# One conv chunk of a decoder layer: four taps on TensorE, or one projection with the taps applied afterwards

## The diff under test

For chunk 2 alone, TensorE projects x once, unscaled by taps (three matmuls in place of twelve). ScalarE writes the last tap's product plus bias; VectorE adds the other three taps from the same PSUM bank, shifted within each sequence. The Tanh of the chunk then reads the finished sum, behind chunk 3's Tanh, and its product comes behind chunk 3's product.

```diff
-            ... ("conv2", 0), ("silu2", 0), ("row_high", 2), ("xbc2", 0),
-            ("logits", 2), ("conv3", 0), ("split_x", -1), ("top", 2), ("silu3", 0), ("k", 1), ("norm0", 1),
-            ("k_out", 1), ("xbc3", 0), ("z0", 0), ...
+            ... ("conv2", 0), ("silu2", 0), ("row_high", 2), ("taps", 0),
+            ("logits", 2), ("conv3", 0), ("split_x", -1), ("top", 2), ("silu3", 0), ("tanh2", 0), ("k", 1), ("norm0", 1),
+            ("k_out", 1), ("xbc3", 0), ("xbc2", 0), ("z0", 0), ...
...
+            load(tap_w[:, :], conv_wc[:, TAPPED, :])
...
-            act.wait_ge(sem("mixer_w"), 2)
+            act.wait_ge(sem("mixer_w"), 3)
...
                     wait(act, "conv", 4 * g + c + 1)
+                    if c == TAPPED:
+                        act.activation(xbc[:, c, :], front[c % 2][:, :], ACT.Identity, bias=convb_half[:, c:c + 1],
+                                       scale=tap_half[:, TAPS - 1:TAPS]).then_inc(sem("first_tap"), 1)
+                        return
...
+            def tapped_tanh(g, p):
+                wait(act, "taps", (TAPS - 1) * (g + 1))
+                wait(act, "xbc", 4 * g + 1)
+                act.activation(th[TAPPED % 2], xbc[:, TAPPED, :], ACT.Tanh).then_inc(sem("conv_tanh"), 1)
...
+            dve.wait_ge(sem("mixer_w"), 2)
+            tapped = slice(TAPPED * P, (TAPPED + 1) * P)
+            v.tensor_copy(conv_f[:, TAPS - 1, tapped], in_w[:, INNER + TAPPED * P:INNER + (TAPPED + 1) * P]
+                          ).then_inc(sem("mixer_w"), 1)
...
+            v.tensor_scalar(tap_half[:, :], tap_w[:, :], 0.5, None, ALU.mult).then_inc(s, 1)
...
             def silu(c):
                 def run(g, p):
-                    wait(dve, "conv_tanh", 4 * g + c + 1)
+                    wait(dve, "conv_tanh", 4 * g + (1, 2, 4, 3)[c])
...
+            def taps(g, p):
+                wait(dve, "first_tap", g + 1)
+                out_all = xbc[:, TAPPED, :].rearrange("p (t l) -> p t l", t=GT)
+                raw = front[TAPPED % 2][:, :].rearrange("p (t l) -> p t l", t=GT)
+                for n, j in enumerate(range(TAPS - 2, -1, -1)):
+                    late_by = TAPS - 1 - j
+                    wait(dve, "taps", (TAPS - 1) * g + n)
+                    v.scalar_tensor_tensor(out_all[:, :, late_by:L], raw[:, :, 0:L - late_by], tap_half[:, j:j + 1],
+                                           out_all[:, :, late_by:L], ALU.mult, ALU.add).then_inc(sem("taps"), 1)
...
-                    for j in range(TAPS):
+                    if c == TAPPED:
+                        ins = three(ps, conv_hi[:, TAPS - 1, w], conv_lo[:, TAPS - 1, w], x_hi[p][:, :, OFF:OFF + L],
+                                    x_lo[p][:, :, OFF:OFF + L])
+                    for j in range(TAPS if c != TAPPED else 0):
...
             def z_proj(h):
                 def run(g, p):
-                    wait(pe, "conv_tanh", 4 * g + 3 + h)
+                    if h == TAPPED % 2:
+                        wait(pe, "taps", (TAPS - 1) * (g + 1))
+                    wait(pe, "conv_tanh", 4 * g + 3)
```

More of the change, by code:

```diff
@@ L44 @@
 TAPS = 4
+TAPPED = 2
 E, TOPK, FF = 16, 4, 512
@@ L65 @@
 N_CONST = 26
-N_WEIGHTS = 19
-N_SCALED = 8
+N_WEIGHTS = 20
+N_SCALED = 9
 PADS_PLANNED, N_PLAN = 3, 17
@@ L70, with decoder_layer @@
 WORDS = STEPS // WORD
-def decoder_layer(nc, x, xT, ctxT, in_wT, conv_w, conv_b, norm_w, out_wT, dt_bias, a_log, d_param,
+def decoder_layer(nc, x, xT, ctxT, in_wT, conv_w, conv_wc, conv_b, norm_w, out_wT, dt_bias, a_log, d_param,
                   wq, bq, wk, bk, wv, bv, keysT, w1T, b1T, w2T, b2, rwT, rb, out):
@@ L132, in decoder_layer @@
         convb_half = sb("convb_half", [P, 4])
+        tap_w = sb("tap_w", [P, TAPS])
+        tap_half = sb("tap_half", [P, TAPS])
         out_wn = sb("out_wn", [P, 2, D])
@@ L760, in top_exp @@
                                ).then_inc(sem("row_copies"), 1)
-            group_loop(act, {"split_x": split_x, "gate_T_out": gate_T, "x2_T_out": x2_T, "row_high": row_high,
+            group_loop(act, {"split_x": split_x, "tanh2": tapped_tanh, "gate_T_out": gate_T, "x2_T_out": x2_T, "row_high": row_high,
                              "k_out": k_out, "top_exp": top_exp, "x1_T_out": x1_T, "q_out": q_out,
@@ L1102, in positions @@
                 v.tensor_copy(pos[p][:, :], pos_f[:, :]).then_inc(sem("pos"), 1)
-            group_loop(dve, {"dt": group_dt, "xdt": times_dt, "cb_masked": mask_cb, "res1": residual1,
+            group_loop(dve, {"dt": group_dt, "taps": taps, "xdt": times_dt, "cb_masked": mask_cb, "res1": residual1,
                              "norm0": norm0, "v_out": v_out, "neg_max": row_max, "res2": residual2,
@@ L1532, in _ @@
                 down(j, j % ROWS_RING, ex[j - STEPS])
-_INS = ["x", "xT", "ctxT", "in_wT", "conv_w", "conv_b", "norm_w", "out_wT", "dt_bias", "a_log", "d_param",
+_INS = ["x", "xT", "ctxT", "in_wT", "conv_w", "conv_wc", "conv_b", "norm_w", "out_wT", "dt_bias", "a_log", "d_param",
         "wq", "bq", "wk", "bk", "wv", "bv", "keysT", "w1T", "b1T", "w2T", "b2", "rwT", "rb"]
@@ L1552 @@
         x=xx, xT=xx.reshape(TOKENS, D).T, ctxT=cc.transpose(2, 0, 1), in_wT=inw.T,
-        conv_w=cw.reshape(CONV, TAPS).T.reshape(-1), conv_b=cb.reshape(4, P).T, norm_w=nw.reshape(2, P).T,
+        conv_w=cw.reshape(CONV, TAPS).T.reshape(-1), conv_wc=cw.reshape(4, P, TAPS).transpose(1, 0, 2), conv_b=cb.reshape(4, P).T, norm_w=nw.reshape(2, P).T,
         out_wT=ow.T.reshape(2, P, D).transpose(1, 0, 2), dt_bias=dtb, a_log=al, d_param=dp,
```

## The computation

```python
zxbcdt = einsum('bld,ed->ble', x, in_proj_w)
xBC = zxbcdt[..., 256:768]                        # 512 channels = 4 chunks of 128
# depthwise, causal, 4 taps, zeros ahead of each sequence
xBC_c = conv(xBC, conv_w, padding=(3, 0), groups=512)
xBC = silu(xBC_c + conv_b)
x_part, B_part, C_part = split(xBC, [256, 384])   # chunks 0 and 1, chunk 2, chunk 3
```

## Where the time went without the edit

| | |
|---|---|
| median of three runs | 681.75 us |
| profiled execution, its time and its span | 683.18 us, 681.3 us |
| TensorE (PE) busy | 537.7 us, 79% |
| VectorE (DVE) busy | 466.2 us, 68% |
| ScalarE (ACT) busy | 356.8 us, 52% |
| GpSimd (POOL) busy | 407.1 us, 60% |
| mean granted TensorE clock | 0.906 of full speed |

### One profiled run, no edit

The page is one execution under the profiler, slowest core; times in us unless marked ns, Lnnn a source line. Parts: engine busy times, 40 slices in busy tenths (PEclk is TensorE's granted clock), DMA queues, the critical chain, the costliest instruction groups (busy, mean ns, idle before and its releaser), DMA issues.

```text
span 681.3 us, 17490 instructions
## 1 busy us (share of the span) xinstructions
PE 537.7 (79%) x5099; PEld 472.2 (69%) x5100; DVE 466.2 (68%) x1217; ACT 356.8 (52%) x802; POOL 407.1 (60%) x438
## 2 busy tenths in 40 slices
PE   3999999899999999953208999999999999992000
PEld 3878888777777787742107889889899899892000
DVE  1855687687878787873815787787787787782675
ACT  0445565465656565632206667667667667670133
POOL 5233245768686868667762665665565566664564
PEclk9999999899999999975557999999999999997555
DMA  7021122323232322222583322232232223222894
GB/s 259 16 56 57 48 72 75 96 81 100 77 105 73 105 68 82 64 74 78 114 123 75 83 79 65 79 87 71 72 89 72 80 74 85 81 63 65 232 279 136
DMA packets 82581, 62.83 MB, mean 92 GB/s; under 512 B 14506, under 2 KB 72498, under 8 KB 82417
## 3 DMA queue, kind: packets, MB, share of 16 engines
q1 hardware_dynamic: 62498, 39.68, 21.7%
q0 software_dynamic: 9280, 17.08, 8.1%
q10 hardware_dynamic: 10768, 5.66, 3.4%
HBM read 38.99 MB, written 25.46 MB: 95 GB/s over the span
## 4 chain that ended last, share of the span: by engine, by line
PE 53%; DVE 13%; POOL 13%; issue 12%; DMA 5%; ACT 2%; SPq 1%; POOLq 0%; ACTq 0%; DVEq 0%
POOL rows_dram L580 9%; PE bank L1257 8%; PE bank L1258 8%; PE bank L1259 8%; PE bank L1504 6%; PE bank L1503 6%; PE bank L1505 5%; DMA arena<-parts_dram 3%; PE bank L1477 3%; POOL rstd L551 2%; PE bank L1265 2%; PE bank L1507 1%; PE bank L1349 1%; DMA arena<-in_xT_dram 1%; DVE x L966 1%
## 5 line engine op out<-in xcount | busy, mean ns | idle before, releaser
L599 POOL DMA_INDIRECT parts_dram<-arena x160 | 159.5, 997 | 109.6 <-issue 60.5
L776 ACT ACTIVATE arena<-bank,b_s 128x256 f32<-128x256 f32 x320 | 132.5, 465 | 73.1 <-DVE arena L1171 61.6
L580 POOL DMA_INDIRECT rows_dram<-rows,pos x128 | 131.0, 1023 | 60.4 <-issue 35.3
L1503 PE MATMUL bank<-w,arena 128*128 x640 | 122.9, 220 | 1.8 <-DVE arena L1171 1.8
L1504 PE MATMUL bank<-w,arena 128*128 x640 | 122.2, 220 | 0.0
L1505 PE MATMUL bank<-w,arena 128*128 x640 | 121.7, 219 | 0.0
L1257 PE MATMUL bank<-arena,w_hi 128*128 128x256 f16 x320 | 88.3, 276 | 0.4
L1259 PE MATMUL bank<-arena,w_hi 128*128 128x256 f16 x320 | 88.1, 275 | 0.0
L1258 PE MATMUL bank<-arena,w_lo 128*128 128x256 f16 x320 | 88.1, 275 | 0.0
L1180 DVE TENSOR_TENSOR arena<-bank,arena 128x256 f32<-128x256 f32 x80 | 33.9, 424 | 59.6 <-PE bank L1505 59.6
L1503 PEld LDWEIGHTS bank<-w,arena 128*128 128x128 f16 x640 | 62.5, 98 | 6.9 <-issue 4.4
(11 more groups left out here) (223 smaller groups left out, 1322.9 us busy)
## 6 DMA issues: line engine op xcount, KB each, us to landing
arena<-rows_dram SPq DMA_DIRECT2D x80, 130.0 KB, 2.3
arena<-parts_dram SPq DMA_DIRECT2D x32, 256.0 KB, 5.0
w_stage<-in_w1T_dram SPq DMA_DIRECT2D x16, 256.0 KB, 3.8
w_stage<-in_w2T_dram SPq DMA_DIRECT2D x16, 256.0 KB, 3.0
parts_dram<-arena POOLq DMA_INDIRECT x160
arena<-in_xT_dram SPq DMA_DIRECT2D x4, 512.0 KB, 6.9
xT_g<-in_xT_dram SPq DMA_DIRECT2D x8, 256.0 KB, 3.8
arena<-in_x_dram SPq DMA_DIRECT2D x8, 256.0 KB, 3.0
```

The lines of the kernel that those rows point to most:

```text
L580: pool.indirect_dma_start(rows_dram, bass.IndirectOffsetOnAxis(ap=pos[p][:, n:n + 1], axis=0), rows[p][:, t, k, :], None).then_inc(sem(f"r ...
L599: pool.indirect_dma_start(parts_dram, bass.IndirectOffsetOnAxis(ap=dst, axis=0), y_s[b % Y_RING][:, i, :], None, bounds_check=limit, oob_i ...
L776: act.activation(hid[p][:, f, :], hb[:, (f % 2) * STEP:(f % 2 + 1) * STEP], ACT.Gelu, bias=b1_s[:, bass.ds(ex, 1), f:f + 1].rearrange("p e ...
L1503: mm(ps, h[:, f, 1, rows_of_i], w2[:, 0, :], start=(f == 0), stop=False)
```

## Timing with the edit

Run time went up by 1.2%.

The changed kernel took 690.73 us in the median of four runs (687.89 to 691.29), beside 681.7 us for the kernel before, now also in four runs: 9.0 us more by the medians. The ratio over all runs is 1.012, with a 95% interval of 1.0096 to 1.0144, so 8.2 us more (0.012 x 681.7). The profiled execution is the fastest of the four, 687.89 us, while the one of the kernel before, 683.18 us, lies above that kernel's median; so the traces show less of the difference than the times do.

The account below looks back on a forecast made before the run. The prediction took a ring of GpSimd and VectorE to pace the steady iterations, TensorE the first 290 us only apparently. 681.75 + 7.8 (turns) - 3.7 (first iterations) + 0.5 (setup) = 686.4 us; predicted 686.5 us, range 679 to 693 us.

Parts of the forecast that it names:

- the 2.07 us of TensorE: TensorE's iteration: nine fewer matmuls, starts 0.23 us apart, free 2.07 us, which do not set the steady pace.
- a ring of GpSimd and VectorE: Steady iterations: positions, eight row stores, roots, x2 normalisation, VectorE's work and next positions set the pace; grows 1.56 us a turn.
- The price of the taps: VectorE's full stretch: three added operations, each priced like the product of the same shape, 0.69 us; 2.07 us in.
- a wait of 0.51 us that goes: VectorE's stretch, before chunk 2's product: the 0.51 us wait for the Tanh should go, as the taps need no Tanh.
- 1.56 us a turn net: The ring's growth per turn: 2.07 us of taps in, the 0.51 us Tanh wait out.
- the 7.8 us of the sum: Five full turns, iterations 3 to 7, each longer by 1.56 us: +7.8 us.
- The give-back of 3.7 us: First two or three iterations, no rows to send: shorter projection counts, z projections wait for chunk 3's Tanh; about 3.7 us back.
- The setup: Before the iterations: a dependent copy and a small load are added, about 0.5 us.

## Afterwards

### Why the prediction of a slower kernel was right

The prediction was 686.5 us (679 to 693), slower, and the kernel took 690.73 us. The main cause: the three tap operations stand on VectorE in the stretch between the normalisation of x2 and a group's row positions, and this stretch is part of a ring with GpSimd that sets the pace of the steady iterations: GpSimd needs the positions for its row stores and then makes the root that the next normalisation waits for. With the three tap operations alone taken out of the changed kernel, it took 679.41 us, 0.9955 of the kernel before. Below, a turn is the time from the end of one group's positions to the next group's; the traces have five full ones, 34.3 us each in the steady state before.

- **That the 2.07 us of TensorE that the change saves per iteration lie off the path.** Right. With the nine matmuls alone taken out of the kernel before, it took 679.69 us, a ratio of 0.9967 (0.9945 to 0.9988), although eight iterations times 2.07 us are 16.6 us. VectorE's stretch stayed at 20.65 us (20.52 us before), and the x2 normalisation still waited 1.64 us for GpSimd's root.

- **That a ring of GpSimd and VectorE sets the pace.** Right. In the changed kernel GpSimd's part, from the positions back to the next normalisation, stayed at 13.9 to 14.2 us (14.05 us before) and only VectorE's part grew, from 20.5 to 22.6 us in the third turn. With the positions computed ahead of the causal mask and of two products behind it (the mixes), all VectorE work the same, the changed kernel took 681.92 us, a ratio of 1.0027 (1.001 to 1.0043). So most of the cost hangs on the place in the ring and not on the load. The 0.7% between this kernel and the one with the taps taken out is not explained by any run, and the load may have a part in it.

- **The price of the taps: 0.69 us each, less a wait of 0.51 us that goes, 1.56 us a turn net.** The operation was priced well: three took 2.29 us. The wait, for the Tanh of chunk 2, went. The net was not the same in all turns. Between the traces before and after, four turns grew by 2.25, 2.05, 1.17 and 0.58 us and the first of the five not at all, as the wait that went there was 2.03 us long; with and without the taps in the changed kernel, the five turns differ by 2.09, 2.14, 1.86, 1.05 and 1.05 us, 8.2 us together, beside the 7.8 us of the sum. Things that the sum had no term for lie behind the spread, told in the next two points.

- **A term that was missing: TensorE's clock.** In two of the changed kernel's turns the granted clock fell to 0.50, the lower of its two levels (1.2 GHz), for over 3 us, after TensorE had waited for the router's choice (in the third turn it had been busy 1.40 of 3 us). Its products for the causal mask then came late, and VectorE waited 1.16 and 0.96 us inside the stretch. The Trainium skill, "TensorE: Matmul & The Clock Gate", section "What's actually happening", says that a gate gives TensorE one of two clocks by how busy it has been; on the two levels the trace agrees, with 0.50 and 1.00 in the stretches read. Six matmuls put into TensorE's wait for the router left VectorE no wait before the mask and took two turns from about 36.5 to 35.5 us, but the time, a ratio of 1.0111, did not move beyond its interval. The low clock can come from the longer ring alone: three operations at the taps' place in the kernel before, with all its matmuls, brought two such turns at a mean clock of 0.93, and 692.05 us. A part of the loss needs no low clock: the fourth turns of that kernel and of the changed one ran at full clock and took 35.49 us each, beside 34.32 us before.

- **A second missing term: short operations beside GpSimd.** A small sum on VectorE, the carry of the router's counts, was 0.95 us long in the steady turns before and 0.18 us after, and the copy of the rows from 0.68 us became 1.02 us on average:

Groups of the kernel before, 150 to 282 us (count, busy us, mean ns, idle before):

```profile
L1080 DVE TENSOR_TENSOR carry<-carry,group_n 128x16 bf16<-128x16 bf16 x4 | 3.8, 950 | 0.0
L1033 DVE TENSOR_TENSOR rows<-x,rows 128x512 f16<-128x512 f32 x4 | 2.7, 681 | 0.0
```

The same groups of the changed kernel, 150 to 285 us:

```profile
L1061 DVE TENSOR_TENSOR rows<-x,rows 128x512 f16<-128x512 f32 x4 | 4.1, 1024 | 0.0
...
L1108 DVE TENSOR_TENSOR carry<-carry,group_n 128x16 bf16<-128x16 bf16 x4 | 0.7, 175 | 0.0
```

Before, the sum ran beside GpSimd's spreading of the decay columns (207.46 to 209.61 us in the third turn); after the change it comes when that has ended. This gives back 0.78 us of the taps' time in each turn, and the copy takes 0.34 us of it away again, so turns at full clock grew by less than the sum said. In the fourth turn, at full clock in both kernels, the stretch grew by 1.05 us: 2.2 us for the taps, less 0.78 us around the wait that went, 0.78 us for the sum and 0.12 us for a normalisation, plus 0.47 us for the copy, and the rest in small operations. It is an accident of timing: with the taps taken out, the sum is 0.98 us again and the copy 0.68 us.

- **The give-back of 3.7 us in the first iterations, where TensorE is nearly always busy.** Mis-sized. The first x2 normalisation came 1.2 us earlier and the first positions only 0.2 us, as VectorE's added work stands ahead of those too: from that normalisation to those positions it took 19.26 us before, 20.29 us after, and 18.31 us with the taps taken out. The matmuls alone, without the taps and the new order, brought the first positions 3.8 us earlier. **The setup, 0.5 us for a dependent copy and a small load:** nothing of it shows; the first group's step sizes are copied at 32.6 us instead of 32.7 us.

- **The size.** Predicted 4.8 us, measured 8.2 us by the ratio; the term that was most off is the give-back of 3.7 us, of which the traces show 0.2 us at the first positions. In the traces the first positions come 0.2 us earlier, the turns add 5.9 us, and the last row store is 5.8 us later (359.14 instead of 353.34 us), of which 4.7 us are left at the end of the span. The traced execution, 687.89 us, is the fastest of four; where the others (690.34 to 691.29 us) spent about 3 us more is not shown by any trace.

That the sum of the turns came out close (7.8 us predicted, 8.2 us with and without the taps, 5.9 us between the traces before and after) was partly chance: the missing clock and the missing changes of the short operations worked against each other.

### What to carry to other kernels

Before work is moved from a full engine to a half idle one, look for a ring: two engines that each wait for the other once an iteration, with a stretch in between in which one of them has no hole. Inside that stretch even an engine that is busy 68% of the whole span has no time to give, while the fullest engine, if it stands off the ring, has little to gain: nine matmuls fewer in each iteration were worth 0.3%. Holes outside the stretch are not free by themselves either: three operations put there cost 1.1%. The order of the work inside the stretch can be worth more than the load: computing what the other engine waits for about 2 us earlier undid most of the loss (1.0027 in place of 1.012), with no work removed.

### What the runs showed of the hardware

- VectorE and GpSimd can lengthen each other's operations. The 128x4 root on GpSimd took 1.01 us with VectorE idle, and 1.45 us where two operations of VectorE that each have two SBUF inputs, a product and then an added one, ran beside it. A 128x16 sum on VectorE took 0.18 us with GpSimd idle and 0.95 us beside GpSimd's select over 128x1024. The Trainium skill, "GPSIMD Engine Reference", section "Specifications", says that GpSimd shares its SBUF interfaces with VectorE and contends with operations that have two SBUF inputs; both pairs here agree. Not every such pair costs: beside the product alone a root took 1.04 us. A hole of VectorE that lies beside GpSimd's critical work is not free: with three operations spread over such holes the way from the positions back to the normalisation took 14.75 us instead of 14.05 us, a part of that kernel's loss (689.51 us, a ratio of 1.0108).
- In the changed kernel's third turn TensorE waited 1.80 us for the router's choice up to 209.20 us, and its granted clock was 0.50 from 212 to 214 us. What such a fall costs depends on what stands there: with the nine matmuls alone taken out, the clock fell too in the second turn (to half at 167 to 170 us), VectorE waited 0.4 us before the mask, and that turn took 34.76 us, 0.44 us more than before; with the taps, VectorE waited 1.16 and 0.96 us.
